# Neighbourhood attention on one core: values stationary in four column tiles, masked projection, and weighing ahead of the transposes

## The chip, the cores and the metric

The kernel runs on one core of a Trainium2 chip. The metric is the time of one execution on the device in microseconds. The profile is of one execution of its own; its times are in microseconds unless marked ns.

## What is computed

An image batch of 8 x 128 channels x 56 x 56 goes through one block: layer norm over channels, attention of every pixel over its 7 x 7 neighbourhood (16 heads of 8 channels, with a bias by relative place), a projection and a residual, then a feed-forward layer in which each pixel uses 2 of 8 experts. The change is in the attention.

```python
q, k, v = (qkv[0] * scale, qkv[1], qkv[2])
...
l = jnp.einsum('bhijd,bhijd->bhij', q, kac) + bias_i[:, :, bj][None]
...
attn = jax.nn.softmax(logits, axis=-1)
...
out = out + attn[..., t, None] * vac
...
out = out.transpose(0, 2, 3, 1, 4).reshape(B, H, W, C)
y = out @ proj_w.T + proj_b
```

## The kernel before, in words

The image is cut into strips of 4 rows, a strip into 14 tiles of 4 x 4 pixels. A tile's 16 queries look at a window of 10 x 10 = 100 keys. Two strips are a pair (56 pairs in the batch), two neighbouring tiles a unit, so a strip has 7 units and a pair 14. A loop `body(I, J, par)` runs over the pairs on every engine; its 14 slots `m` are one unit each. Beside unit `m` of pair J a slot may hold a step of the layer norm and of q, k, v for a pair three ahead (`A_STEPS`: slot 1 mean, 3 variance, 8 spread, 9 q, 10 k, 12 v) and a step of the router for a pair two behind (`R_STEPS`: on TensorE slots 4, 5, 10, on VectorE 5, 6, 7, 9, 11, 13). Nothing but the written order and the semaphores sets what runs when; each engine goes through its own list.

A unit passes through these places, each some slots after the last (`L_T`, `L_V`, `L_P`, `L_H`, `L_F` are those lags):

- `scores` (TensorE, L513): 12 bf16/fp16 matmuls of 100 columns, in two row tiles of 64 rows; waits for `max_done` of the unit before, since there is one pair of score banks.
- `add_bias` (VectorE, L681): four fused additions with a running maximum.
- `exps` (ScalarE, L1060): four exponentials.
- `transposes` (TensorE, L522), 3 slots later: four, of 128 x 100 numbers each; the eviction `t_evict` (ScalarE, L1068) writes `pt`, keys on partitions.
- `weigh` (TensorE, L536), 4 slots later: four fp32 matmuls. The weights (100 keys x 128 query-and-head columns) are stationary, 64 channels of v and a column of ones stream: every one of the 8 heads gets all 64 channels, and the sum of its weights.
- `sums`, `own_head`, `pick` (VectorE, L692, L699, L709), 5 slots later: the reciprocals of the 4 sums, laid out with zeros where the channel is not the head's own, and the product with the 256 weighed numbers.
- `split_l` (GpSimd, L961): the low half of the product, for 16-bit matmuls.
- `fold_heads` (TensorE, L549), once per strip: 28 matmuls that add up the heads' parts and put channels on partitions; `o_evict` (ScalarE, L1075); `proj` (TensorE, L494), one fp32 matmul of 224 columns; `add_res` (VectorE, L717) adds the residual.

`weigh` writes bank 4 or 5 in turn and waits for `om_done` of the unit two before; VectorE's `sums` waits for `av_done`.

Of the kernel before, what the change touches and what calls it, by code (L numbers as in the profile page):

```python
# [22 lines left out]
BF16 = mybir.dt.bfloat16  # L23
# [10 lines left out]
TS = 4  # L34
# [14 lines left out]
VW = 2 * 64 + 1  # L49
# [9 lines left out]
TURN = 128 + NQ + 8 + 128  # L59
# [17 lines left out]
L_T, L_V, L_P, L_H, L_F = 3, 4, 5, 6, 7  # L77
# [5 lines left out]
AVW = 66  # L83

def build(nc, x, qkv_w_t, rpb, proj_w_t, proj_b, w_router, w1, b1, w2, b2, cst, win, cst2, out):
# [9 lines left out]
    with ExitStack() as ctx:  # L96
# [21 lines left out]
        fold = cst_sb[:, 128:128 + NQ]  # L118
        own = cst_sb[:, 128 + NQ:128 + NQ + 8]
        avg = cst_sb[:, 128 + NQ + 8:TURN]  # L120
# [23 lines left out]
        def asb(name, shape, dt=FP32):  # L144
# [69 lines left out]
        om_h = om[:].bitcast(BF16)[:, :, :, :, 1::2]  # L214
# [6 lines left out]
        ps_val = [bank[i][:, 0:4 * AVW].rearrange("p (a k) -> p a k", a=4)[:, :, 0:64] for i in (4, 5)]  # L221
        ps_sum = [bank[i][:, 64:64 + 2 * 2 * AVW].rearrange("p (t c) -> p t c", t=2)[:, :, 0:2] for i in (4, 5)]
        ps_own = [bank[i][:, 320:352].rearrange("p (k h) -> p k h", k=4) for i in (4, 5)]
# [12 lines left out]
        with nc.Block() as block:  # L236
# [34 lines left out]
            FOLD, EVICT, PROJECT = UNITS - 1 + L_F, UNITS + L_F, UNITS + L_F + 1  # L271
# [30 lines left out]
            def _(sp):  # L302
# [66 lines left out]
                def body(I, J, par):  # L369
# [63 lines left out]
            def _(pe):  # L433
# [3 lines left out]
                pe.wait_ge(s["zeroed"], 2)  # L437

# [86 lines left out]
                def weigh(J, m, par):  # L525
# [5 lines left out]
                    if not (isinstance(n, int) and n < 2):  # L531
                        pe.wait_ge(s["om_done"], n - 1)
# [952 lines left out]
```

## Time and profile before

| | us |
|---|---|
| median of 3 runs | 2880.77 |
| lowest to highest | 2880.51 to 2890.62 |
| the profiled execution | 2888.97 |
| its span | 2887.1 |

The span is from the first to the last instruction of the profiled execution. Attention fills it from about 100 to 2090 us; the experts and the final sum follow. A row of the profile gives an engine's or a group's busy time, which is the time in which at least one of its instructions ran; matmuls overlap each other, so the mean of one times the count is more than their busy time. PE is TensorE, PEld its weight loads, DVE VectorE, ACT ScalarE, POOL GpSimd. L with a number is a line of the kernel.

### The profile page before, as it was taken

Reading aid. Unit: us, or ns where it says so; the run is one execution under the profiler, and the core shown is the slowest. Engines: PE = TensorE matmul, PEld = TensorE weight load, DVE = VectorE, ACT = ScalarE, POOL = GpSimd, SP = SyncE. Lnnn points to the kernel's source line nnn. Section 1 sums busy time; section 2 is a strip of 40 time slices with the busy share of each in tenths; the row PEclk is TensorE's granted clock in tenths of the full one; section 3 lists DMA queues with packets and bytes.
Section 4 is the critical chain, followed back from the end, with each engine's and each line's share of the span. In section 5 each row is a group of like instructions: output and inputs, shape, how many; then the busy total and the mean of one; then the engine's idle time right before and its main releaser. Section 6 shows DMA issues by size and latency. Waiting matters only on the chain. (4 is left out here: it accounts for less than half of the span.)

```text
span 2887.1 us, 100193 instructions
## 1 busy us (share of the span) xinstructions
PE 2611.9 (90%) x31450; PEld 2177.2 (75%) x31451; DVE 2207.1 (76%) x11775; ACT 2095.4 (73%) x5724; POOL 1583.7 (55%) x2025
## 2 busy tenths in 40 slices
PE   3789999999999999999999999999939999999733
PEld 2578888888888888888888888888826666677522
DVE  2458888888888888888888888888758888888656
ACT  0358888888888888888888888888837777777500
POOL 2025555555555555555555555556657777777700
PEclk9689999999999999999999999999969999999955
DMA  2476665666666566666656656666475445445398
GB/s 46 105 138 127 130 133 128 134 131 133 132 134 132 130 131 130 130 131 134 132 128 128 129 128 129 133 130 128 108 134 124 116 117 118 114 118 114 91 277 243
DMA packets 713929, 377.36 MB, mean 131 GB/s; under 512 B 422528, under 2 KB 669984, under 8 KB 713504
## 3 DMA queue, kind: packets, MB, share of 16 engines
q1 hardware_dynamic: 660704, 235.97, 44.0%
q10 hardware_dynamic: 24192, 81.67, 8.6%
q0 software_dynamic: 28608, 54.48, 6.3%
q8 instruction: 214, 3.51, 0.6%
q14 instruction: 211, 1.73, 0.2%
HBM read 233.43 MB, written 98.11 MB: 115 GB/s over the span
## 5 line engine op out<-in xcount | busy, mean ns | idle before, releaser
L1060 ACT ACTIVATE pr<-sc,nmx 128x100 f32<-128x100 f32 x3136 | 921.6, 370 | 49.7 <-DVE nmx L681 49.0
L961 POOL TENSOR_TENSOR oml<-om 128x256 f16<-128x256 f32 x784 | 479.9, 612 | 768.2 <-DVE om L709 759.5
L536 PE MATMUL bank<-vwin,pt 100*128 100x65 f32 x6272 | 802.3, 271 | 6.5 <-issue 6.2
L536 PEld LDWEIGHTS bank<-vwin,pt 100*128 100x128 f32 x6272 | 770.5, 194 | 11.6 <-issue 6.8
L681 DVE CUSTOM_DVE_ANT_0 sc<-bank,near 128x100 f32<-128x100 f32 x3136 | 633.6, 257 | 182.9 <-PE bank L513 165.1
L1068 ACT ACTIVATE pt<-bank 100x512 f32<-100x512 f32 x784 | 460.8, 588 | 177.1 <-PE bank L522 168.1
L1404 ACT ACTIVATE work<-bank,b_sb 128x512 f32<-128x512 f32 (+1 forms) x735 | 436.7, 700 | 167.5 <-PE bank L1280 165.7
L1386 POOL DMA_INDIRECT yrows<-ye,meta x420 | 449.7, 1071 | 154.6 <-issue 109.8
L522 PE MATMUL bank<-cst_sb,pr 128*100 128x128 f32 x3136 | 509.9, 286 | 0.0
L929 POOL DMA_INDIRECT xrows<-rows,idx x448 | 433.9, 969 | 114.8 <-issue 74.5
L513 PE MATMUL bank<-kimg,held 64*128 64x100 bf16 (+1 forms) x9408 | 382.6, 214 | 56.8 <-DVE nmx L681 53.6
L513 PEld LDWEIGHTS bank<-kimg,held 64*128 64x128 bf16 (+1 forms) x9408 | 254.0, 95 | 170.0 <-issue 78.1
L1331 DVE TENSOR_TENSOR work<-work 128x512 bf16<-128x512 f32 x420 | 290.2, 691 | 103.4 <-ACT work L1404 93.8
L522 PEld LDWEIGHTS bank<-cst_sb,pr 128*100 128x100 f32 x3136 | 312.3, 129 | 75.3 <-ACT pr L1060 0.3
L709 DVE TENSOR_TENSOR om<-bank,orec 128x256 f32<-128x256 f32 x784 | 332.4, 424 | 26.7
L1280 PE MATMUL bank<-xT,held 128*128 128x512 bf16 x1260 | 291.3, 381 | 49.6 <-DMA xT<-xrows 41.8
L1294 PEld LDWEIGHTS bank<-held,work 128*128 128x128 bf16 x5040 | 290.1, 98 | 24.9 <-issue 0.5
L1294 PE MATMUL bank<-held,work 128*128 x5040 | 298.4, 219 | 0.0
L681 DVE DVE_READ_ACCUMULATOR2_ANT nmx<- 128x1 f32 x3136 | 259.4, 83 | 1.4
L1280 PEld LDWEIGHTS bank<-xT,held 128*128 x1260 | 115.2, 98 | 190.7 <-issue 65.8
L699 DVE TENSOR_TENSOR orec<-bank,rec 128x32 f32<-128x32 f32 x784 | 150.1, 191 | 27.2
L1314 PE MATMUL bank<-cst_sb,ys 112*128 112x112 f32 x224 | 56.5, 407 | 102.7 <-DVE ys L1360 102.7
(132 smaller groups left out, 2990.8 us busy)
## 6 DMA issues: line engine op xcount, KB each, us to landing
vwin<-v_pix SPq DMA_DIRECT2D x1120, 60.5 KB
near<-bias_rows ACTq DMA_DIRECT2D x112, 600.0 KB, 4.8
work<-yrows SPq DMA_DIRECT2D x112, 224.0 KB, 3.9
held<-qring SPq DMA_DIRECT2D x896, 14.0 KB
v_pix<-vrow SPq DMA_DIRECT2D x56, 225.8 KB
xin<-in_x SPq DMA_DIRECT2D x56, 224.0 KB
xres<-in_x SPq DMA_DIRECT2D x112, 112.0 KB
x<-xres SPq DMA_DIRECT2D x112, 112.0 KB
```

Of the source, the lines that this page charges most:

```text
L513: mm = pe.matmul(ps_s[blk][:, t, :], q_, kh_[rows_], start=n == 0, stop=n == 2)
L522: mm = pe.transpose(ps_t[m % 2][0:NKEY, k * 128:(k + 1) * 128], pr[:, ring(m, par), k, :], ident)
L536: mm = pe.matmul(bank[4 + m % 2][:, at:at + 65], pt[:, m % 2, 2 * t + blk, :], vwin[:, st, 2 * u + t, 64 * blk:64 * blk + 65], start=True, ...
L681: i = v.tensor_tensor_reduce(out=sc[:, ring(m, par), k, :], in0=ps_s[k % 2][:, k // 2, :], in1=near[:, st, ct, k, :], scale=-1.0, scalar=- ...
L929: g.indirect_dma_start(out=xrows, out_offset=bass.IndirectOffsetOnAxis(ap=idx[:, par, j, n:n + 1], axis=0), in_=rowsi[:, par, j, n, :], in ...
L961: g.tensor_tensor(oml[:, st, u], om[:, st, u], om_h[:, st, u], ALU.subtract).then_inc(s["oml_done"], 1)
L1060: i = a.activation(pr[:, r, k, :], sc[:, r, k, :], ACT.Exp, bias=nmx[:, r, k:k + 1], scale=-1.0)
L1068: i = a.activation(pt[:, m % 2].rearrange("p a q -> p (a q)"), ps_t[m % 2][0:NKEY, :], ACT.Copy)
L1280: mm = pe.matmul(ps_h[f][:, :], a_[:, w], xT[:, r % XR, part, :], start=n == 0, stop=n == 2)
L1294: mm = pe.matmul(o[:, g * C:(g + 1) * C], a_[:, slot, tok], b_[:, w], start=f == 0 and g == 0 and n == 0, stop=f == FC - 1 and g == 3 and ...
L1386: g.indirect_dma_start(out=yrows, out_offset=bass.IndirectOffsetOnAxis(ap=meta[:, r, q, 1:2].bitcast(U32), axis=0), in_=ye[:, r % XR, q, : ...
L1404: j = a.activation(h[:, slot], ps_h[f][:, :], ACT.Relu, bias=b1_sb[:, bass.ds(e * FC + f, 1)])
```

## The change

The weighing turns round. Now 32 channels of v (4 heads) are stationary, in one of four column tiles of the array, and the 64 weight columns of those 4 heads (4 heads x 16 queries) stream past: 8 matmuls a unit write 32 partitions each, so that channels lie on partitions. Four more, with 32 columns of ones stationary, stream the weights of both tiles and write the sums, repeated over the 32 partitions. `sums` takes the reciprocals of 128 sums per partition, `divide` multiplies 128 weighed numbers by them. Each channel has its own head's result and those of 3 others of its group. `proj` takes the own ones: four fp32 matmuls over 224 columns add up, the h-th with a copy of the projection's weights that is zero but for the channels whose head is the h-th of its group (`proj_g`, made once). `own_head`, `split_l`, `fold_heads` and `o_evict` fall away. The projection stands at slots 6 and 13, where it stood at 1 and 8; `load_res` moves ahead on SP's queue. In each slot TensorE weighs before it transposes.

```diff
-VW = 2 * 64 + 1
+VW = C
...
+GH = 4
...
-L_T, L_V, L_P, L_H, L_F = 3, 4, 5, 6, 7
+L_T, L_V, L_P = 3, 4, 5
...
-        rec = asb("rec", [128, 4])
-        orec = asb("orec", [128, 4, 8])
-        fold_b = asb("fold_b", [128, NQ], BF16)
-        oml = asb("oml", [128, 2, UNITS, 4, 64], FP16)
-        om = asb("om", [128, 2, UNITS, 4, 64])
-        osb = asb("osb", [C, 2, STRIP])
+        ones_k = asb("ones_k", [NKEY, 32])
+        rec = asb("rec", [128, 2 * GH * NQ])
+        on = asb("on", [128, 2, NTILE, GH, NQ])
+        proj_g = asb("proj_g", [C, GH, C])
...
-        ps_val = [bank[i][:, 0:4 * AVW].rearrange("p (a k) -> p a k", a=4)[:, :, 0:64] for i in (4, 5)]
-        ps_sum = [bank[i][:, 64:64 + 2 * 2 * AVW].rearrange("p (t c) -> p t c", t=2)[:, :, 0:2] for i in (4, 5)]
-        ps_own = [bank[i][:, 320:352].rearrange("p (k h) -> p k h", k=4) for i in (4, 5)]
+        ps_val = [bank[i][:, 0:2 * GH * NQ] for i in (4, 5)]
+        ps_sum = [bank[i][:, 2 * GH * NQ:4 * GH * NQ] for i in (4, 5)]
...
-            FOLD, EVICT, PROJECT = UNITS - 1 + L_F, UNITS + L_F, UNITS + L_F + 1
+            PROJECT = UNITS + L_P + 1
...
                     windows(J, 1, tail and J == PAIRS - 1)
+                    load_res(J, 0)
                     if more:
                         spread_q(J + 1, 1 - par)
                     if not early(J, 1):
                         store_x1(J - 1, 1)
-                    load_res(J, 0)
                     if more:
                         windows(J + 1, 0, tail)
                     load_res(J, 1)
...
                 def proj(J, st):
 
-                    pe.wait_ge(s["o_out"], 2 * J + st + 1)
-                    pe.matmul(ps_o, proj_w_sb[:], osb[:, st], start=True, stop=True)\
-                        .then_inc(s["proj_done"], 1)
+                    pe.wait_ge(s["om_done"], UPP * J + UNITS * (st + 1))
+                    if not (isinstance(J, int) and J == 0 and st == 0):
+                        pe.wait_ge(s["proj_out"], 2 * J + st)
+                    if st == 0 and not early(J, 2):
+                        pe.wait_ge(s["r_cap"], J)
+                    for h in range(GH):
+                        mm = pe.matmul(ps_o.rearrange("p (r t c) -> p r t c", r=TS, c=TS), proj_g[:, h, :],
+                                       on[:, st, :, h, :].rearrange("p t (r c) -> p r t c", c=TS),
+                                       start=h == 0, stop=h == GH - 1)
+                    mm.then_inc(s["proj_done"], 1)
...
+                    keys = pt[:, m % 2].rearrange("k (t b) q -> k t (b q)", t=2)
+                    o = bank[4 + m % 2]
                     for t in range(2):
-                        for blk in range(2):
-                            at = (2 * t + blk) * AVW - blk
-                            mm = pe.matmul(bank[4 + m % 2][:, at:at + 65], pt[:, m % 2, 2 * t + blk, :],
-                                           vwin[:, st, 2 * u + t, 64 * blk:64 * blk + 65], start=True, stop=True)
+                        for g in range(4):
+                            mm = pe.matmul(o[32 * g:32 * g + 32, t * 64:t * 64 + 64], vwin[:, st, 2 * u + t, 32 * g:32 * g + 32],
+                                           keys[:, t, 64 * g:64 * g + 64], start=True, stop=True)
+                    for g in range(4):
+                        mm = pe.matmul(o[32 * g:32 * g + 32, 128:256].rearrange("p (t k) -> p t k", t=2), ones_k[:],
+                                       keys[:, :, 64 * g:64 * g + 64], start=True, stop=True)
                     mm.then_inc(s["av_done"], 1)
-
-                def fold_heads(J, st):
-
-                    pe.wait_ge(s["oml_done"], UPP * J + UNITS * (st + 1))
-                    if not (isinstance(J, int) and J == 0 and st == 0):
-                        pe.wait_ge(s["proj_out"], 2 * J + st)
-                    if st == 0 and not early(J, 2):
-                        pe.wait_ge(s["r_cap"], J)
-                    for t in range(NTILE):
-                        for n, part in enumerate((om_h, oml)):
-                            mm = pe.matmul(ps_o[:, t * NQ:(t + 1) * NQ],
-                                           part[:, st, t // 2, 2 * (t % 2):2 * (t % 2) + 2, :].rearrange("p b c -> p (b c)"),
-                                           fold_b[:], start=n == 0, stop=n == 1)
-                    mm.then_inc(s["o_done"], 1)
...
-                            for d, step in ((L_T, transposes), (L_V, weigh)):
+                            for d, step in ((L_V, weigh), (L_T, transposes)):
                                 if reached(J, m, d):
                                     step(*back(J, m, par, d))
...
-                            for d, step in ((FOLD, fold_heads), (PROJECT, proj)):
-                                if strip_ends(J, m, par, d):
-                                    step(*strip_ends(J, m, par, d))
+                            if strip_ends(J, m, par, PROJECT):
+                                proj(*strip_ends(J, m, par, PROJECT))
...
-                v.memset(vrow[:, :, 64:65], 1.0).then_inc(s["pad_zero"], 1)
+                v.memset(ones_k[:], 1.0).then_inc(s["ones_set"], 1)
...
-                v.tensor_copy(fold_b[:], fold)
-                for i in range(2):
-                    v.tensor_copy(ps_own[i], own.unsqueeze(1).to_broadcast([128, 4, 8]))
+                v.wait_ge(s["w_in"], 48)
+                v.tensor_tensor(proj_g[:], proj_w_sb[:].unsqueeze(1).to_broadcast([C, GH, C]),
+                                own.unsqueeze(2).to_broadcast([C, GH, C]), ALU.mult).then_inc(s["split_w"], 1)
...
                     v.wait_ge(s["av_done"], n + 1)
                     if not (isinstance(n, int) and n < 1):
-                        v.wait_ge(s["orec_done"], n)
-                    v.reciprocal(rec[:].rearrange("p (t b) -> p t b", t=2), ps_sum[m % 2]).then_inc(s["rec_done"], 1)
-
-                def own_head(J, m, par):
-                    n = UPP * J + m
-                    v.wait_ge(s["rec_done"], n + 1)
-                    if not (isinstance(n, int) and n < 1):
                         v.wait_ge(s["om_done"], n)
-                    v.tensor_tensor(orec[:], ps_own[m % 2], rec[:].unsqueeze(2).to_broadcast([128, 4, 8]), ALU.mult)\
-                        .then_inc(s["orec_done"], 1)
-
-                def pick(J, m, par):
+                    v.reciprocal(rec[:], ps_sum[m % 2]).then_inc(s["rec_done"], 1)
+
+                def divide(J, m, par):
 
                     n = UPP * J + m
                     st, u = divmod(m, UNITS)
-                    v.wait_ge(s["orec_done"], n + 1)
+                    v.wait_ge(s["rec_done"], n + 1)
                     if u == 0 and not (isinstance(J, int) and J == 0):
-                        v.wait_ge(s["o_done"], 2 * J + st - 1)
-                    v.tensor_tensor(om[:, st, u].rearrange("p a (h d) -> p a h d", d=HD),
-                                    ps_val[m % 2].rearrange("p a (h d) -> p a h d", d=HD),
-                                    orec[:].unsqueeze(3).to_broadcast([128, 4, 8, HD]), ALU.mult).then_inc(s["om_done"], 1)
+                        v.wait_ge(s["proj_done"], 2 * J + st - 1)
+                    v.tensor_tensor(on[:, st, 2 * u:2 * u + 2].rearrange("p t h q -> p (t h q)"), ps_val[m % 2], rec[:],
+                                    ALU.mult).then_inc(s["om_done"], 1)
...
-                                own_head(*old)
-                                pick(*old)
+                                divide(*old)
...
-                def split_l(J, m, par):
-                    n = UPP * J + m
-                    st, u = divmod(m, UNITS)
-                    g.wait_ge(s["om_done"], n + 1)
-                    g.tensor_tensor(oml[:, st, u], om[:, st, u], om_h[:, st, u], ALU.subtract).then_inc(s["oml_done"], 1)
...
-                def o_evict(J, st):
-                    a.wait_ge(s["o_done"], 2 * J + st + 1)
-                    if not (isinstance(J, int) and J == 0):
-                        a.wait_ge(s["proj_done"], 2 * J + st - 1)
-                    a.activation(osb[:, st].rearrange("p (r t c) -> p r t c", r=TS, c=TS),
-                                 ps_o.rearrange("p (t r c) -> p r t c", t=NTILE, r=TS), ACT.Copy)\
-                        .then_inc(s["o_out"], 1)
...
-    own = (p[:, None] // NQ == np.arange(8)).astype(np.float32)
+    own = (p[:, None] // HD % GH == np.arange(GH)).astype(np.float32)
```

TensorE at the slot of the variance (slot 3), before; L513 are the scores, L522 the transposes, L536 the weighing, L461 the variance:

```order
L513 MATMUL bank<-kimg,held 128x100 [waits max_done]
L513 MATMUL bank<-kimg,held 128x100 x11
L522 MATMUL bank<-cst_sb,pr 100x128 [waits th_done,exp_done]
L522 MATMUL bank<-cst_sb,pr 100x128 x3
L536 MATMUL bank<-vwin,pt 128x65 [waits om_done,th_done]
L536 MATMUL bank<-vwin,pt 128x65 x3
L461 MATMUL bank<-cst_sb,sq 112x1 [waits sq_done]
L461 MATMUL bank<-cst_sb,sq 112x1 x3
```

and now (L517 the scores, L541 and L544 the weighing, L526 the transposes, L458 the variance):

```order
L517 MATMUL bank<-kimg,held 128x100 [waits max_done]
L517 MATMUL bank<-kimg,held 128x100 x11
L541 MATMUL bank<-pt,vwin 32x64 [waits om_done,th_done]
L541 MATMUL bank<-pt,vwin 32x64 x7
L544 MATMUL bank<-pt,ones_k 32x128 x4
L526 MATMUL bank<-cst_sb,pr 100x128 [waits th_done,exp_done]
L526 MATMUL bank<-cst_sb,pr 100x128 x3
L458 MATMUL bank<-cst_sb,sq 112x1 [waits sq_done]
L458 MATMUL bank<-cst_sb,sq 112x1 x3
```

The wait for `om_done` now stands right behind the scores, with the transposes and the variance behind it.

VectorE at slot 8, before; L681 is the last of the four bias additions (two rows), L651 the norm's step:

```order
L681 ISA sc,nmx<-bank,near 128x100
L681 ISA nmx 128x1
L692 RECIPROCAL rec<-bank 128x4
L699 TENSOR_TENSOR orec<-bank,rec 128x32
L709 TENSOR_TENSOR om<-bank,orec 128x256
L651 TENSOR_TENSOR xn<-xc,bank 128x448
```

and now (L673, L684, L693 and L643):

```order
L673 ISA sc,nmx<-bank,near 128x100
L673 ISA nmx 128x1
L684 RECIPROCAL rec<-bank 128x128
L693 TENSOR_TENSOR on<-bank,rec 128x128
L643 TENSOR_TENSOR xn<-xc,bank 128x448
```

One instruction is gone, the reciprocal has 128 elements per partition for 4, the product 128 for 256.

TensorE where a strip's projection stands, before (slot 1; the folding is one slot earlier), with L456 the mean and L494 the projection:

```order
L536 MATMUL bank<-vwin,pt 128x65 [waits om_done,th_done]
L536 MATMUL bank<-vwin,pt 128x65 x3
L456 MATMUL bank<-xin,cst_sb 128x448 [waits v_out,x_in]
L494 MATMUL bank<-osb,proj_w_sb 128x224 [waits o_out]
L513 MATMUL bank<-kimg,held 128x100 [waits max_done]
L513 MATMUL bank<-kimg,held 128x100 x11
```

and now (slot 13, with L496 the projection):

```order
L526 MATMUL bank<-cst_sb,pr 100x128 [waits th_done,exp_done]
L526 MATMUL bank<-cst_sb,pr 100x128 x3
L496 MATMUL bank<-on,proj_g 128x224 [waits proj_out,om_done]
L496 MATMUL bank<-on,proj_g 128x224 x3
L517 MATMUL bank<-kimg,held 128x100 [waits max_done,q_exp0,k_out]
L517 MATMUL bank<-kimg,held 128x100 x11
```

The projection reads VectorE's product itself and has four matmuls for one.

## Rows read from the trace of the kernel before

**Rows 1.** The page's first part: busy us (share of the span) x instructions.
```profile
PE 2611.9 (90%) x31450; PEld 2177.2 (75%) x31451; DVE 2207.1 (76%) x11775; ACT 2095.4 (73%) x5724; POOL 1583.7 (55%) x2025
```

**Rows 2.** Windows, 200 to 2000 us: PE, PEld, DVE, ACT, POOL busy; clock, DMA share, GB/s.
```profile
200.00:2000.00 1800.00, 1764.25 (x22737) 1553.14 (x22731) 1477.69 (x9914) 1501.89 (x4547) 1007.63 (x1426) 1.00 0.63 130
```

**Rows 3.** Groups of PE, same window: busy us, mean ns | idle before, releaser.
```profile
L536 PE MATMUL bank<-vwin,pt 100*128 100x65 f32 x5728 | 724.7, 269 | 0.0
...
L549 PE MATMUL bank<-fold_b,om 128*128 128x16 bf16 x1428 | 84.1, 170 | 0.0
...
L494 PE MATMUL bank<-osb,proj_w_sb 128*128 128x224 f32 x204 | 56.1, 357 | 0.0
...
L456 PE MATMUL bank<-xin,cst_sb 128*128 128x448 f32 x100 | 48.5, 566 | 0.0
```

**Rows 4.** Order of time, weight loads: start us, us, instruction, count [idle before].
```profile
1005.31 0.33 PEld L513 LDWEIGHTS bank<-kimg,held 64*128 64x128 bf16 x12 [0.28 <-issue]
1005.73 0.39 PEld L522 LDWEIGHTS bank<-cst_sb,pr 128*100 128x100 f32 x4
1006.10 0.97 PEld L536 LDWEIGHTS bank<-vwin,pt 100*128 100x128 f32 x8
1007.14 0.33 PEld L513 LDWEIGHTS bank<-kimg,held 64*128 64x128 bf16 x12
...
1008.83 0.87 PEld L461 LDWEIGHTS bank<-cst_sb,sq 128*112 128x112 f32 x8
1009.71 0.33 PEld L513 LDWEIGHTS bank<-kimg,held 64*128 64x128 bf16 x12
...
1011.35 0.47 PEld L560 LDWEIGHTS bank<-cst_sb,xt 128*112 128x112 f32 x4
1011.99 0.33 PEld L513 LDWEIGHTS bank<-kimg,held 64*128 64x128 bf16 x12 [0.17 <-issue]
...
1032.11 0.93 PEld L487 LDWEIGHTS bank<-qkv_w_sb,xn 128*112 128x112 f32 x8
1033.18 0.32 PEld L513 LDWEIGHTS bank<-kimg,held 64*128 64x128 bf16 x12
```

**Rows 5.** Order of time, DVE, same columns.
```profile
1005.98 0.26 DVE L681 CUSTOM_DVE_ANT_0 sc<-bank,near 128x100 f32<-128x100 f32 x1
...
1012.67 0.26 DVE L681 CUSTOM_DVE_ANT_0 sc<-bank,near 128x100 f32<-128x100 f32 x1 [0.68 <-PE bank L513]
...
1013.40 0.18 DVE L692 RECIPROCAL rec<-bank 128x4 f32<-128x4 f32 x1
1013.61 0.19 DVE L699 TENSOR_TENSOR orec<-bank,rec 128x32 f32<-128x32 f32 x1
1013.84 0.42 DVE L709 TENSOR_TENSOR om<-bank,orec 128x256 f32<-128x256 f32 x1
1014.18 0.86 DVE L723 BATCH_NORM_STATS2 bns<-xtr 112x6 f32<-112x128 f32 x4
```

**Rows 6.** Groups of DVE, 200 to 2000 us, columns as in rows 3.
```profile
L709 DVE TENSOR_TENSOR om<-bank,orec 128x256 f32<-128x256 f32 x716 | 303.6, 424 | 24.4
...
L692 DVE RECIPROCAL rec<-bank 128x4 f32<-128x4 f32 x716 | 127.3, 178 | 0.4
...
L642 DVE TENSOR_TENSOR xc<-xin,bank 128x448 f32<-128x448 f32 x50 | 31.0, 621 | 23.3 <-PE bank L456 23.3
...
L776 DVE RECIPROCAL rows<-eg 112x4 f32<-112x4 f32 x51 | 9.1, 179 | 4.9
...
L647 DVE TENSOR_SCALAR ve<-bank 112x4 f32<-112x4 f32 x50 | 8.1, 162 | 19.9 <-PE bank L461 19.9
...
L764 DVE COPY cap<-bank 112x8 f32<-112x8 f32 x51 | 8.0, 157 | 0.0
...
L743 DVE TENSOR_TENSOR gap<-top 112x4 f32<-112x4 f32 x51 | 7.4, 145 | 0.0
```

**Rows 7.** The page's costliest groups: the eviction of the transposes.
```profile
L1068 ACT ACTIVATE pt<-bank 100x512 f32<-100x512 f32 x784 | 460.8, 588 | 177.1 <-PE bank L522 168.1
```

More of the change, by code:

```diff
@@ L58 @@
 MASKED = -1.0e30
-TURN = 128 + NQ + 8 + 128
+GH = 4
+TURN = 128 + GH + 128
 GRUN = (GW - 1) * PADW + GW
@@ L117, in build @@
         ident = cst_sb[:, 0:128]
-        fold = cst_sb[:, 128:128 + NQ]
-        own = cst_sb[:, 128 + NQ:128 + NQ + 8]
-        avg = cst_sb[:, 128 + NQ + 8:TURN]
+        own = cst_sb[:, 128:128 + GH]
+        avg = cst_sb[:, 128 + GH:TURN]
         proj_w_sb = sb("proj_w_sb", [C, C])
@@ L437, in _ @@
                 pe.wait_ge(s["zeroed"], 2)
+                pe.wait_ge(s["ones_set"], 1)
+                pe.wait_ge(s["split_w"], 1)
                 pe.wait_ge(s["c_small"], 32)
@@ L605, in body @@
                         if J is not None:
-                            for d, step in ((FOLD, fold_heads), (PROJECT, proj)):
-                                if strip_ends(J, m, par, d):
-                                    step(*strip_ends(J, m, par, d))
+                            if strip_ends(J, m, par, PROJECT):
+                                proj(*strip_ends(J, m, par, PROJECT))
                 pairs(pe, body)
-                for m in range(L_F + 2):
-                    for d, step in ((L_T, transposes), (L_V, weigh)):
+                for m in range(PROJECT - UNITS + 1):
+                    for d, step in ((L_V, weigh), (L_T, transposes)):
                         if m < d:
                             step(*back(PAIRS, m, PAIRS % 2, d))
-                    for d, step in ((FOLD, fold_heads), (PROJECT, proj)):
-                        if strip_ends(PAIRS, m, PAIRS % 2, d):
-                            step(*strip_ends(PAIRS, m, PAIRS % 2, d))
+                    if strip_ends(PAIRS, m, PAIRS % 2, PROJECT):
+                        proj(*strip_ends(PAIRS, m, PAIRS % 2, PROJECT))
                 for Q in (PAIRS - 2, PAIRS - 1):
@@ L826, in _ @@
                 pairs(v, body)
-                for m in range(L_F + 2):
+                for m in range(PROJECT - UNITS + 1):
                     if m < L_P:
@@ L830, in _ @@
                     if m < L_P:
-                        own_head(*back(PAIRS, m, PAIRS % 2, L_P))
-                        pick(*back(PAIRS, m, PAIRS % 2, L_P))
+                        divide(*back(PAIRS, m, PAIRS % 2, L_P))
                     if strip_ends(PAIRS, m, PAIRS % 2, PROJECT):
@@ L979, in _ @@
                 pairs(g, body)
-                for m in range(L_H):
-                    split_l(*back(PAIRS, m, PAIRS % 2, L_H))
                 places_ = sorted(SCATTERS)
@@ L1026, in a_v @@
                     a.wait_ge(s["v_done"], I + 1)
-                    if isinstance(I, int) and I == 0:
-                        a.wait_ge(s["pad_zero"], 2)
-                    else:
+                    if not early(I, 1):
                         a.wait_ge(s["v_store"], 16 * I)
-                    for blk in range(2):
-                        i = a.activation(vrow[:, :, 65 * blk:65 * blk + 64],
-                                         ps_a[0:HALF, :].rearrange("p (n c) -> p n c", n=NROW)[:, :, 64 * blk:64 * blk + 64],
-                                         ACT.Copy)
-                    i.then_inc(s["v_out"], 1)
+                    a.activation(vrow[:].rearrange("p n c -> p (n c)"), ps_a[0:HALF, :], ACT.Copy).then_inc(s["v_out"], 1)
                 def near_bias(J, st):
@@ L1131, in body @@
                                 t_evict(*back(J, m, par, L_T))
-                            if strip_ends(J, m, par, EVICT):
-                                o_evict(*strip_ends(J, m, par, EVICT))
                         if I is not None and m in A_STEPS:
@@ L1143, in _ @@
                 pairs(a, body)
-                for m in range(L_F + 2):
+                for m in range(PROJECT - UNITS + 1):
                     if m < L_T:
@@ L1150, in _ @@
                         a.activation(w1h, stage1[:], ACT.Copy).then_inc(s["split_h"], 1)
-                    if strip_ends(PAIRS, m, PAIRS % 2, EVICT):
-                        o_evict(*strip_ends(PAIRS, m, PAIRS % 2, EVICT))
                 copy_rows(PAIRS - 3, (PAIRS - 3) % 2)
@@ L1420, in constants @@
     ident = np.eye(128)
[L1421 to L1422 removed]
+    own = (p[:, None] // HD % GH == np.arange(GH)).astype(np.float32)
     avg = np.full((128, 128), 1.0 / C)
     turn = (p[:, None] // NQ == p // NQ) & (p[:, None] % NQ == NQ - 1 - p % NQ)
[L1425 removed]
+    cst = np.concatenate([ident, own, avg, turn], 1).astype(np.float32)
     win = np.full((TS, TS, 3, 3, KW, KW), MASKED, np.float32)
```

14 lines of the change are left out of this document (4 added, 10 removed).

## The prediction

> **What bounds the kernel now.** I read the engine shares first, then one even stretch, then its groups of instructions, then pieces in order of time. The shares [rows 1] put TensorE (PE) at 90% of the span, VectorE (DVE) at 76%, ScalarE (ACT) at 73%. The stretch from 200 to 2000 us [rows 2] is attention alone, at the full granted clock: PE is busy 1764 of 1800 us, DVE 1478, ACT 1502. So PE sets the pace, and DVE has 18% to spare. L536, the weighing, has 5728 instructions there [rows 3]; a unit has 4 calls, and an fp32 call is two instructions, so these are 716 units of 2.514 us, 35.2 us for a pair of strips (14 units). There are 56 pairs: one microsecond per pair is 56 us of the total.
>
> A unit on PE [rows 4]: scores from 1005.31 to 1005.73, transposes to 1006.10, weighing to 1007.14, where the next scores start: 0.42, 0.37 and 1.04 us. A unit on DVE [rows 5]: four additions of the bias from 1012.67 to 1013.40 (0.73 us), reciprocal to 1013.61 (0.21), own_head to 1013.84 (0.23), pick to 1014.18 (0.34), 1.51 us in all; the bracket shows that DVE had first waited 0.68 us for PE's scores. The rest of a pair is steps put into single slots: layer norm, q, k and v, and the router.
>
> **The change, part by part.**
> PE loses the old weighing (724.7 us over 716 units, 1.01 each, 14.2 a pair [rows 3]) and the folding (two groups of 1428, 84.1 us each, over 102 strips: 1.65 a strip, 3.3 a pair). It gains a weighing of 12 fp32 calls, 8 over 64 columns and 4 over 128, so 24 loads and matmuls, in four column tiles. No row shows a column tile. One after another, these 1,024 columns would cost 2.2 us, by the fp32 calls over 448 columns (48.5 us over 50 calls, 2.2 ns a column [rows 3]); four abreast, 0.55 us. I take 0.9: the nearest row is the scores', the only matmuls that lie in tiles beside each other, 12 in 0.42 us or 35 ns apiece [rows 4]; 24 of these are 0.84, and I add a little for the change of tiles.
> The projection becomes four accumulating fp32 calls over 224 columns for one. One costs 0.55 us (56.1 us over 102 [rows 3]), four at most 2.2, and at least 1.1 by the 448-column call; I take 1.8, as masked weights have to be loaded each time: 3.6 a pair for 1.1. PE's busy time per pair goes from 34.5 (1764.25 / 716 x 14) to 34.5 - 14.2 - 3.3 - 1.1 + 12.6 + 3.6 = 32.1.
>
> The Trainium skill (TensorEngine Tiling (Array Packing), Tiling Modes) says that tiles work independently and can load weights and multiply in parallel. By that the weighing would take the 0.55 us, DVE's waits below would shrink to about 1.1 us a pair, and the forecast would be some 2,950 us; no row here has four tiles.
>
> DVE is where the change costs. It loses own_head and half of pick: the product now has 128 elements per partition for 256. At the slope between 256 and 448 elements (424 and 621 ns [rows 6], 1.03 ns an element) it takes 0.29, and spaced as pick is (0.08 less), 0.21. But the reciprocal, of 4 elements until now, is of 128, because the sums come out once per query and head, repeated over 32 partitions. That is in no row. Four elements take 178 ns out of PSUM [rows 6]; a plain copy out of PSUM takes 157, a scalar addition out of PSUM 162; the reciprocal out of SBUF takes 179, a subtraction there 145. So four reciprocals cost 16 to 34 ns more than their neighbours. Either that is a fixed start, and further elements cost 1.03 ns each: 178 + 124 x 1.03 = 0.31 us. Or it belongs to the four elements, 4.0 to 8.5 ns each above the usual 1.03: 5.0 to 9.5 ns an element, 0.80 to 1.36 us. I take the copy, the neighbour that does least: 21 / 4 + 1.03 = 6.3 ns, so 178 + 124 x 6.3 = 0.96 us, and 0.99 with the 0.03 us until the product that waits for it. Per unit DVE then has 0.99 + 0.21 for 0.21 + 0.23 + 0.34: 0.42 us more, 5.9 a pair. From 28.9 busy (1477.69 / 716 x 14) it goes to 34.8, with 0.4 of small gaps that stay to 35.2. **That is as much as a whole pair takes now**, and PE's 32.1 hides it no longer.
>
> Nor do the two run free of each other. The weighing in a slot waits for the product of the slot before (om_done: two banks), now as then. From that product PE needs 0.07 (start) + 0.9 + 0.37 + its step + 0.67 (scores until the bias addition, 1005.31 to 1005.98 [rows 4, 5]), so 2.0 us and its step, until DVE can add the next bias but one; DVE needs 0.73 + 0.99 + 0.21 = 1.93 and its own steps. DVE waits wherever PE's step is the longer. Take a_var, 0.88 us (1008.83 to 1009.71 [rows 4]): its result is there 0.07 + 0.9 + 0.37 + 0.88 + 0.1 = 2.3 us after the product, where DVE could begin a_guess after 1.85: 0.5 lost. a_guess is 0.1 long, so DVE is free at 2.4, but the scores come at 2.9: another 0.4. By the same sum r_turn (0.64 [rows 4], in a slot that already began late) loses 0.4; a_mean (0.9), whose result a_center waits for, 0.5; a_v (1.07 [rows 4]) against small router steps of about 0.7, 0.4; the projections, 1.8 each against 1.0 to 1.2 of router steps and add_res, 0.5 and 0.4. Together 3.1 us a pair; at the other steps DVE is the later one. Sum: 35.2 + 3.1 = 38.3 us a pair, 3.1 more than now, **56 x 3.1 = 174 us**.
>
> What costs nothing. Weighing ahead of the transposes: these come 0.9 us later, and then the eviction (0.59 us [rows 7]); the next weighing needs it one slot, 2.7 us, after this one began, so 0.5 us or more of cover is left, and if that were gone the weighing would start late by what is missing. The exponentials behind the eviction on ACT come due three slots later. ACT loses o_evict and POOL the splitting of om, neither of them a bound. On SP's queue load_res moves ahead of the spreading of q and a store of x1, as the projections come two slots earlier; the store it waits for was issued a pair before, and what it is moved past waits for DVE's and PE's events. Rows of v shrink from 129 words to 128. At the start one DVE product of 512 elements (about 0.7 us) stands for smaller copies.
>
> Sum against the profiled execution: 2,889 + 174 = 3,063 us, so 3,060. That execution is 8 us (0.3%) above the median of the runs.
>
> **The rivals.**
> B, faster: the reciprocal's extra is a fixed start. Then DVE's pair is 28.9 + 14 x (0.34 + 0.21 - 0.78) + 0.4 = 26.1, and PE bounds again, with 32.1 and its 2% of gaps, or up to 34 where the old weighing's tail was counted twice: 33.5, 56 x 1.7 less than now, 2,795 us. It decides below 0.74 us for the reciprocal (4.5 ns an element), where the 38.3 falls to 35.2. For it: only four elements were ever timed. Against it: both reciprocals, out of PSUM and out of SBUF, stand above every neighbour.
>
> D, a still dearer reciprocal, by the subtraction's row 9.5 ns an element: 1.36 us, DVE 28.9 + 14 x (1.39 + 0.21 - 0.78) + 0.4 = 40.8; the waits shrink to about 1.3 as PE gets ahead: 42.1, 386 us more than now, 3,275. Against it: that neighbour reads two inputs from another memory. The trace agrees in direction (178 ns against 157); four elements can't settle the size.
>
> C, the column tiles run one after the other: weighing 2.2 us, PE 32.1 + 14 x 1.3 = 50.3, 51.3 with its gaps, 902 us more than now, 3,790. Against it: the scores do better in their tiles.
>
> **How the numbers follow.** Forecast 0.65, D 0.15, B 0.13, C 0.07. The forecast's own bounds: a reciprocal of 0.80 with a weighing of 0.55 gives 33.0 + 3 = 36 a pair, 2,930 us; a weighing of 1.2, or a reciprocal of 1.1, gives up to 3,190. The range 2,910 to 3,300 takes in these and D and leaves out B and C. A measurement of this kernel tells about 0.5%, 14 us, from no change. Faster is most of B, 0.12; same 0.05, from B's edge and the forecast's low end; slower 0.83.
>
> **What would show it.** In the changed profile: the reciprocal at 0.8 to 1.1 us; DVE at 90% or more of the stretch, its idle time at a_var, a_mean, a_v and the projections; PE below 92%, its idle time ended by DVE; weighing 0.9 us from its first load to the transposes; a unit 2.7 us. A reciprocal under 0.7 us, or PE still at 98%, would make the forecast wrong.

## Result and profile after

The changed kernel took 3,056.5 us (median of 4 runs, 3,052.4 to 3,061.0) for 2,882.4 before: a ratio of 1.060, 95% interval 1.057 to 1.063, slower by 174 us. The forecast was 3,060. Over all later comparisons the kernel before had medians of 2,886 to 2,892 us, so differences under 10 us between kernels are not read.

The engine shares and the same stretch as [rows 1] and [rows 2]:

```profile
PE 2514.9 (82%) x41426; PEld 1855.4 (61%) x41531; DVE 2510.8 (82%) x10989; ACT 2092.2 (68%) x5556; POOL 1107.4 (36%) x1241
```
```profile
200.00:2000.00 1800.00, 1543.44 (x29110) 1151.18 (x29108) 1594.10 (x8367) 1366.50 (x4002) 527.08 (x650) 0.97 0.55 120
```

TensorE falls from 1,764 to 1,543 us of 1,800, VectorE rises from 1,478 to 1,594 and is now the fuller one, and the mean granted clock is no longer 1.00. The groups that answer to [rows 3], [rows 6] and [rows 7], from 200 to 2,000 us:

```profile
L684 DVE RECIPROCAL rec<-bank 128x128 f32<-128x128 f32 x652 | 621.2, 953 | 0.3
...
L1033 ACT ACTIVATE pt<-bank 100x512 f32<-100x512 f32 x652 | 385.9, 592 | 362.9 <-PE bank L526 355.6 <-issue 6.9
...
L541 PE MATMUL bank<-pt,vwin 100*32 100x64 f32 x10432 | 286.3, 227 | 228.0 <-DVE on L693 159.1 <-ACT pt L1033 59.6 <-issue 6.6
L544 PE MATMUL bank<-pt,ones_k 100*32 100x128 f32 x5218 | 277.0, 278 | 0.0
...
L693 DVE TENSOR_TENSOR on<-bank,rec 128x128 f32<-128x128 f32 x652 | 190.1, 292 | 22.5
...
L496 PE MATMUL bank<-on,proj_g 128*128 128x224 f32 x744 | 156.2, 353 | 0.0
```

There are 652 units for 716: 2.76 us a unit, 38.65 a pair of strips. TensorE now stands idle for 228 us right before the weighing (0.35 us a unit; before, 0), and ScalarE for 363 us before it evicts the transposes. Pieces in order of time show the first of these: weight loads, and two pieces of VectorE:

```profile
1003.27 0.33 PEld L517 LDWEIGHTS bank<-kimg,held 64*128 64x128 bf16 x12
1004.40 0.30 PEld L541 LDWEIGHTS bank<-pt,vwin 100*32 100x32 f32 x16 [0.80 <-issue]
1004.60 0.21 PEld L544 LDWEIGHTS bank<-pt,ones_k 100*32 100x32 f32 x8
1005.01 0.39 PEld L526 LDWEIGHTS bank<-cst_sb,pr 128*100 128x100 f32 x4 [0.20 <-issue]
```
```profile
1003.01 0.95 DVE L684 RECIPROCAL rec<-bank 128x128 f32<-128x128 f32 x1
1003.99 0.29 DVE L693 TENSOR_TENSOR on<-bank,rec 128x128 f32<-128x128 f32 x1
```

The scores are loaded by 1003.60; the weighing starts only at 1004.40, 0.12 us after VectorE's product ends (1004.28). The transposes, which need nothing of that, stand behind it. The bracket says "issue" here and ScalarE elsewhere; the 0.12 us tells more than the label.

### The profile page after: what moved, and what is told of

Read it like the earlier page. It is cut to its first block and busy times, and to the rows that moved or that the text cites. A ratio compares the mean times of both kernels' runs of the same rounds, so it can differ in the third digit from the quotient of the medians.

```text
span 3055.9 us, 117619 instructions
## 1 busy us (share of the span) xinstructions
PE 2514.9 (82%) x41426; PEld 1855.4 (61%) x41531; DVE 2510.8 (82%) x10989; ACT 2092.2 (68%) x5556; POOL 1107.4 (36%) x1241
## 5 line engine op out<-in xcount | busy, mean ns | idle before, releaser
L684 DVE RECIPROCAL rec<-bank 128x128 f32<-128x128 f32 x784 | 747.0, 953 | 1.2 <-PE bank L544 0.5
L673 DVE CUSTOM_DVE_ANT_0 sc<-bank,near 128x100 f32<-128x100 f32 x3136 | 631.4, 257 | 111.7 <-PE bank L517 89.7
L541 PE MATMUL bank<-pt,vwin 100*32 100x64 f32 x12544 | 348.3, 229 | 269.0 <-DVE on L693 185.8
L526 PE MATMUL bank<-cst_sb,pr 128*100 128x128 f32 x3136 | 529.0, 294 | 0.0
L541 PEld LDWEIGHTS bank<-pt,vwin 100*32 100x32 f32 x12544 | 228.6, 112 | 369.8 <-ACT pt L1033 262.1
L517 PE MATMUL bank<-kimg,held 64*128 64x100 bf16 (+1 forms) x9408 | 389.2, 217 | 55.3 <-DVE nmx L673 50.4
L526 PEld LDWEIGHTS bank<-cst_sb,pr 128*100 128x100 f32 x3136 | 323.2, 132 | 164.6 <-issue 115.4
L517 PEld LDWEIGHTS bank<-kimg,held 64*128 64x128 bf16 (+1 forms) x9408 | 258.6, 96 | 238.7 <-issue 126.7
L544 PE MATMUL bank<-pt,ones_k 100*32 100x128 f32 x6272 | 336.7, 281 | 0.0
L1233 PE MATMUL bank<-xT,held 128*128 128x512 bf16 x1156 | 269.0, 382 | 71.7 <-DMA xT<-xrows 42.3
L673 DVE DVE_READ_ACCUMULATOR2_ANT nmx<- 128x1 f32 x3136 | 260.6, 83 | 0.6 <-issue 0.2
L693 DVE TENSOR_TENSOR on<-bank,rec 128x128 f32<-128x128 f32 x784 | 228.6, 292 | 27.0
L896 POOL TENSOR_TENSOR rs<-ve,powc 112x4 f32<-112x4 f32 x56 | 58.8, 1050 | 455.9 <-ACT nm L1048 455.9
```

What stands on the lines that cost most here:

```text
L517: mm = pe.matmul(ps_s[blk][:, t, :], q_, kh_[rows_], start=n == 0, stop=n == 2)
L526: mm = pe.transpose(ps_t[m % 2][0:NKEY, k * 128:(k + 1) * 128], pr[:, ring(m, par), k, :], ident)
L541: mm = pe.matmul(o[32 * g:32 * g + 32, t * 64:t * 64 + 64], vwin[:, st, 2 * u + t, 32 * g:32 * g + 32], keys[:, t, 64 * g:64 * g + 64], st ...
L673: i = v.tensor_tensor_reduce(out=sc[:, ring(m, par), k, :], in0=ps_s[k % 2][:, k // 2, :], in1=near[:, st, ct, k, :], scale=-1.0, scalar=- ...
L684: v.reciprocal(rec[:], ps_sum[m % 2]).then_inc(s["rec_done"], 1)
L1233: mm = pe.matmul(ps_h[f][:, :], a_[:, w], xT[:, r % XR, part, :], start=n == 0, stop=n == 2)
```

## Experiments

All but one are edits of the changed kernel; the 174 us are to be divided between the wide reciprocal, the order, and the rest of the change. Three dots in a diff stand for lines left out.

**1. Transposes first again.**

```diff
-for d, step in ((L_V, weigh), (L_T, transposes)):
+for d, step in ((L_T, transposes), (L_V, weigh)):
```

> The changed kernel with one part undone: in each slot TensorE transposes before it weighs again, as the kernel before did. Theory (the wide reciprocal makes DVE the bound, the order adds to it): the transposes fill TensorE's wait for the product, the way from a product to the next scores is 0.4 us shorter, DVE's idle time before the scores and the projections' results shrinks and TensorE's clock falls less often; about 1 us a pair less, 2,990 to 3,020 us. Rival (the order is innocent): 3,045 to 3,065. Rival (the order is the main cause): 2,900 or less.

2,936 us (1.015, 1.012 to 1.018), between the theory and the last rival: 120 us come back from two words exchanged (in the loop and in its tail). The order was neither free nor the whole.

```profile
200.00:2000.00 1800.00, 1665.03 (x30807) 1177.50 (x30804) 1674.50 (x8874) 1429.31 (x4237) 557.71 (x689) 1.00 0.57 127
```
```profile
L541 PE MATMUL bank<-pt,vwin 100*32 100x64 f32 x11040 | 297.6, 224 | 69.1 <-DVE on L693 53.3 <-ACT pt L1033 15.7
```

VectorE is 93% full here, and the clock is back at 1.00. TensorE's idle time ahead of the weighing is 69 us for 228.

**2. The old kernel with the weighing first**, the opposite edit in the kernel before.

> The kernel before with that one part of the change alone: weighing ahead of the transposes. Theory: TensorE is the bound there, and the weighing now waits for the eviction of transposes that ended only one set of scores earlier; 0.4 us are lost in each slot without a step of TensorE, 2 us a pair, about 2,990 us. Rival (nothing hangs on the order): within 15 us of 2,882.

3,386 us (3,233 to 3,423 in 4 runs, so no ratio is given): even the fastest is far above theory and rival. The time goes with the mean granted clock: 3,233 us at 0.864, 3,384 and 3,388 at 0.82, 3,423 at 0.807; that the clock is the cause is not shown. Five stretches of 4 us from the run of 3,423 us, columns as in [rows 2]:

```profile
1012.00:1016.00 4.00, 3.62 (x46) 2.96 (x41) 2.52 (x15) 4.00 (x13) 1.63 (x3) 1.00 0.48 114
1016.00:1020.00 4.00, 3.36 (x31) 2.97 (x31) 3.75 (x27) 3.17 (x11) 1.55 (x2) 0.77 0.75 118
1020.00:1024.00 4.00, 4.00 (x29) 3.57 (x29) 0.85 (x7) 1.74 (x6) 2.05 (x4) 0.50 0.57 139
...
1032.00:1036.00 4.00, 4.00 (x25) 2.82 (x24) 1.58 (x9) 1.79 (x4) 1.55 (x2) 0.60 0.06 17
1036.00:1040.00 4.00, 3.74 (x47) 3.33 (x41) 3.36 (x23) 3.44 (x11) 1.67 (x3) 1.00 0.31 86
```

TensorE was idle for 0.38 us of the first 4 and 0.64 of the next 4, in which the clock falls; it stands at half, 1.2 GHz, for some 17 us. Over 200 to 2,000 us its mean is 0.81. Why the old kernel falls there so much more often than the changed one, whose mean is 0.97, stays open. It settles nothing on the changed kernel.

**3. and 4. A copy for the reciprocal; a reciprocal of half the columns.**

```diff
-v.reciprocal(rec[:], ps_sum[m % 2])
+v.tensor_copy(rec[:], ps_sum[m % 2])                                  (3)
...
+v.memset(rec[:], 1.0)                                                 (4, once at the start)
...
+v.reciprocal(rec[:, 0:GH * NQ], ps_sum[m % 2][:, 0:GH * NQ])          (4)
```

Run 3 leaves out the division, run 4 that of one tile of the two.

> The changed kernel with a copy of the 128 sums in the place of their reciprocals (the division is left out, so the sums multiply). Theory (the reciprocal's 0.95 us is what it costs): the copy takes about 0.26 us, DVE loses 9.7 us a pair and TensorE, at 32 to 33.5 us a pair, bounds again: 2,740 to 2,800 us. Rival (the order and the waits between the engines set the pace): 2,950 or more. Rival (the column tiles are dear): 2,880 or more.

> The changed kernel with the reciprocals of one tile of the two (64 of the 128 elements; the other tile is left undivided). Theory: 6.25 ns an element, so 0.55 us for the instruction, DVE 5.6 us a pair less and about level with TensorE: 2,800 to 2,880 us. If the cost were a fixed start, the instruction would still take 0.88 us or more and the time would be 3,020 or more.

The copy: 2,901 us (1.003, 1.000 to 1.006). Half: 2,962 us (1.023, 1.020 to 1.027). Both came out above what theory expected.

```profile
L684 DVE COPY rec<-bank 128x128 f32<-128x128 f32 x704 | 201.2, 286 | 0.5
```
```profile
L685 DVE RECIPROCAL rec<-bank 128x64 f32<-128x64 f32 x683 | 377.4, 553 | 0.4
```

The reciprocal takes 178 ns for 4 elements, 553 for 64 and 953 for 128, one line of 6.25 ns an element. What it takes above a copy, 0.67 us a unit, is worth 156 us. But with that off VectorE the kernel is still no faster than before, though no engine is full in it (TensorE 1,645 us of 1,800, ScalarE 1,462, VectorE 1,319). The time is that of the rival of dear column tiles, but not its reason: the weighing takes 0.61 us in the rows above, less than forecast.

**5. Both edits, transposes first and copy.**

> The changed kernel with both partial edits at once: transposes ahead of the weighing again, and a copy in place of the reciprocal (the division is left out). Apart, the order gave back 120 us (3,056 to 2,936) and the copy 156 us (3,056 to 2,901). Theory: they are two separate costs, so they add: 3,056 - 120 - 156 = 2,780 us, between 2,740 and 2,810, with TensorE at over 95% of the stretch from 200 to 2,000 us. Rival: both free the same wait (the transposes, their eviction and the weighing take turns), so the second gives little after the first: 2,860 to 2,900 us. Rival: the new weighing and projection are themselves as dear as the old ones and the fold: about 2,880 us with TensorE full.

2,859 us (0.986, 0.977 to 0.994), at the lower edge of the first rival (2,860 to 2,900) and far above theory (2,780); TensorE is busy 95% of the stretch. With the copy the order is worth 42 us, with the reciprocal 120: 78 us belong to the two together. So the whole divides: from 2,888 before in this comparison (168 us to the changed kernel), all the rest of the change gives -29 (by the interval between -67 and -16), the reciprocal in place of a copy adds 77 (2,936 less 2,859), the order 42 (2,901 less 2,859), and their meeting 78.

**6. Weighing one unit later**, to give the eviction a slot more.

```diff
-L_T, L_V, L_P = 3, 4, 5
+L_T, L_V, L_P = 3, 5, 6
-PROJECT = UNITS + L_P + 1
+PROJECT = UNITS + L_P
```

> The changed kernel in its own order (weighing ahead of the transposes), with the reciprocal, but with the weighing, and all behind it, one unit later: in a slot TensorE weighs unit n-5 and transposes unit n-3, so the eviction of the transposes has a whole slot more before the weighing waits for it. Theory: the order costs because the weighing stands right behind the eviction that follows the transposes of the slot before, 120 us by the run with the transposes first; one unit more of lag takes that wait away: 2,920 to 2,960 us, and the wait of the weighing for the eviction (219 + 60 us from 200 to 2,000 us) falls below 60 us. Rival: the cost is in the order itself, in that the transposes come late in the slot and ScalarE waits for them with its exponentials behind: 3,030 to 3,060 us, ScalarE's wait for the transposes still about 350 us.

3,045 us (1.050, 1.041 to 1.059): my theory fell. The numbers are those of the rival, ScalarE's idle time before the eviction (358 us) too; run 7 tests it. It is not the eviction, by now two slots old, for which the weighing waits:

```profile
1107.79 0.32 PEld L517 LDWEIGHTS bank<-kimg,held 64*128 64x128 bf16 x12 [0.17 <-issue]
1108.58 0.30 PEld L541 LDWEIGHTS bank<-pt,vwin 100*32 100x32 f32 x16 [0.47 <-ACT pt L1033]
```
```profile
1107.19 0.95 DVE L684 RECIPROCAL rec<-bank 128x128 f32<-128x128 f32 x1
1108.18 0.29 DVE L693 TENSOR_TENSOR on<-bank,rec 128x128 f32<-128x128 f32 x1
```

The label names ScalarE, but the weighing starts 0.11 us after the product, at 1108.47. The division had been moved along with the weighing, so their distance was as before: the right variable was not touched.

**7. The division one unit nearer**, nothing else.

```diff
-L_T, L_V, L_P = 3, 4, 5
+L_T, L_V, L_P = 3, 4, 4
-PROJECT = UNITS + L_P + 1
+PROJECT = UNITS + L_P + 2
```

> The changed kernel, its order and its wide reciprocal as they are, but VectorE divides unit n-4 in a slot, not unit n-5 (the projection stays where it is). Theory, from the run with the weighing one unit later, where the weighing of a unit starts 0.1 us after the division that frees its bank (the product that ends at 1,108.47 us, the weighing's first load at 1,108.58): the order costs because the weighing now stands right behind the scores, and the bank that it writes is freed by a division that VectorE only begins when the biases of the slot before are in, 0.95 + 0.29 us of reciprocal and product against 1.1 us of scores. One unit nearer, that bank is free a whole slot earlier: 2,920 to 2,960 us, as with the transposes first, and the wait of the weighing for the products (159 us from 200 to 2,000 us) falls below 30 us. Rival: the weighing waits for ScalarE's eviction (219 us by the trace), or the late transposes hold ScalarE: 3,030 us or more. Rival: the nearer division makes VectorE wait for the weighing instead: 3,060 to 3,150 us.

2,961 us (1.026, 1.021 to 1.030), at the edge of theory (2,920 to 2,960): 95 us come back with order and reciprocal as they were, and both rivals fall.

```profile
L541 PE MATMUL bank<-pt,vwin 100*32 100x64 f32 x10944 | 300.4, 228 | 78.7 <-ACT pt L1033 72.4
```
```profile
L1033 ACT ACTIVATE pt<-bank 100x512 f32<-100x512 f32 x684 | 403.9, 590 | 282.6 <-PE bank L526 281.9 <-issue 0.5
```

The wait for the products is gone from the weighing's group (159 us before), and the idle time ahead of it falls from 228 to 79 us. This is the cause of most of what the order costs: the weighing writes into a bank that the division of two units earlier must free. With the weighing right behind the scores it comes to that bank 0.37 us sooner, and the transposes queue behind the wait. The clock does not explain the 95 us: its mean is 0.97 here as in the changed kernel. What is left above the run with transposes first (25 us) goes with ScalarE still waiting 283 us for transposes, and with that clock. No run tells these two apart, but the trace speaks for the clock: 28 waits of VectorE behind the router's turn, 36 us in all, lie at half clock, and run 1 has none of them.

**8. to 11. Versions that divide before the transposes.** The sum of a row of exponentials is one number per query and head before the transposes, so 4 reciprocals do; GpSimd, 36% busy, scales the exponentials. Transposes come first, the products with ones go. The lags move with it: division 2 slots behind (`L_N`), transposes 4, weighing 5, copy of the values 6; `r` and `p` are places in rings of buffers.

```diff
-L_T, L_V, L_P = 3, 4, 5
+L_N, L_T, L_V, L_P = 2, 4, 5, 6
...
-v.reciprocal(rec[:], ps_sum[m % 2])
+v.tensor_reduce(tot[:, r], pr[:, p], AX.X, ALU.add)
+v.reciprocal(rec[:, r], tot[:, r])
...
+g.tensor_tensor(pr[:, p], pr[:, p], rec[:, r].unsqueeze(2).to_broadcast([128, 4, NKEY]), ALU.mult)
...
-v.tensor_tensor(on[...], ps_val[m % 2], rec[:], ALU.mult)
+v.tensor_copy(on[...], ps_val[m % 2])
```

> A version that may beat both: transposes first, and the softmax's division ahead of the transposes. VectorE sums the 4 x 100 exponentials of a unit (one reduction) and takes 4 reciprocals instead of 128; GpSimd multiplies the exponentials by them (128 x 400); the weighing drops its four matrix products with ones; VectorE only copies the values out (128 x 128). Lags: divide 2, transpose 4, weigh 5, copy 6 units behind. VectorE per unit, from the run with a copy (1,319 us for 704 units, 1.87 us each): less the product 0.29, plus the reduction (estimate 0.5 us) and a reciprocal of 4 (0.18 us of the kernel before) gives 2.3 us; GpSimd gets 0.9 to 1.0 us a unit more (estimate from its 0.61 us for 256 elements). TensorE falls below its 32.1 us a pair. Theory: TensorE or VectorE bound at 2.3 to 2.45 us a unit, 2,690 to 2,800 us. Rival: GpSimd, with its indirect transfers in the same queue, delivers late, and TensorE waits for it: 2,880 us or more.

> The same with the sums taken by ScalarE as it writes the exponentials (an accumulated output of each of the four instructions), so that VectorE has only the 4 reciprocals and the copy: 1.8 us a unit. Theory, if the accumulation is free for ScalarE: TensorE is the bound, 2,680 to 2,760 us. Rival: the accumulation lengthens each exponential (368 ns) by 100 ns or more, and ScalarE at 2.5 us a unit or more becomes the bound: 2,850 us or more.

The first took 2,862 us (0.986, 0.977 to 0.995), faster than before but above the 2,690 to 2,800 expected. With the sums on ScalarE it took 3,016 (1.039, 1.029 to 1.049), which the rival allows (2,850 or more): the exponentials stay at 371 ns, but each is followed by a reading of the accumulator of 194 ns. ScalarE is busy 1,591 us of 1,800 and the mean clock falls to 0.89; what each of them costs was not told apart.

```profile
L1036 ACT ACTIVATE pr<-sc,nmx 128x100 f32<-128x100 f32 x2651 | 963.7, 371 | 1.2 <-DVE nmx L674 0.7
L1036 ACT ACTIVATION_READ_ACCUMULATOR pr<-sc,nmx 128x1 f32 x2651 | 515.4, 194 | 0.0
```

Two variants of the first followed, the copy of the values one unit nearer, and that copy on ScalarE.

> The version that divides ahead of the transposes (2,862 us), with the copy of the values one unit nearer (5 units behind, not 6). There transposes come first, so that the bank is free in time: theory 2,850 to 2,870 us, no change. If its weighing too waited for the bank, 2,800 us or less.

> The same with the copy of the values on ScalarE, behind the exponentials of the slot. VectorE had 1,617 of 1,800 us there and TensorE 1,610; they take turns over the score banks. VectorE loses 0.26 us of 2.29 us a unit, ScalarE gains about 0.3 us on 2.06 us (estimate, from its eviction of 512 columns at 0.59 us and an exponential of 100 columns at 0.37 us). Theory: VectorE's share was what held the turns, so TensorE rises to over 93%: 2,760 to 2,820 us. Rival: ScalarE at 2.4 us a unit becomes the bound and the time stays at 2,850 to 2,900 us.

2,859 us (0.991, 0.989 to 0.994), no change as expected where the transposes stand first, and 2,900 us (1.003, 1.000 to 1.006), the time of the rival, though ScalarE is not full there either (1,559 us of 1,800). So VectorE's share was not simply what held the version, and what did was not found. In the first of these two one row stood out, as long in run 8 already (2,008 ns):

```profile
L764 DVE TENSOR_TENSOR rows<-rows,eg 112x4 f32<-112x4 f32 x52 | 103.2, 1985 | 1.8
```
```profile
1004.66 2.17 DVE L764 TENSOR_TENSOR rows<-rows,eg 112x4 f32<-112x4 f32 x1
1006.75 0.44 DVE L703 SCALAR_TENSOR_TENSOR xres<-bank,proj_b_sb,xres 128x224 f32<-128x224 f32 x1
```
```profile
1004.81 0.87 POOL L938 TENSOR_TENSOR pr<-pr,rec 128x400 f32<-128x400 f32 x1
1005.62 1.17 POOL L918 TENSOR_TENSOR rows<-xnf,rows 112x512 bf16<-112x512 f32 x1
```

**12. That product on GpSimd**, behind its own long one.

```diff
-v.tensor_tensor(rows[:, par, 1, :, C:C + 1], rows[:, par, 0, :, C:C + 1], eg[:].unsqueeze(2), ALU.mult)
+g.tensor_tensor(rows[:, par, 1, :, C:C + 1], rows[:, par, 0, :, C:C + 1], eg[:].unsqueeze(2), ALU.mult)
```

> The version that divides ahead of the transposes, with the copy 5 units behind (2,859 us), and one product of 112 x 4 moved from VectorE to GpSimd. In that version this product, whose operands are both in SBUF, took VectorE 1,985 ns once a pair, where the changed kernel had 167: in the timeline it starts at 1,004.66 us, while GpSimd runs a 128 x 400 and a 112 x 512 product back to back, and ends as those end. Theory: VectorE is held by GpSimd's long operation there, 2.0 us a pair less the wait, and VectorE and TensorE take turns, so most of it comes back: 56 pairs by 1.2 to 2.0 us, 2,745 to 2,795 us. Rival: that slot has room behind it, and little comes back: 2,830 to 2,860 us. Rival: GpSimd now waits in its own queue for VectorE's reciprocal and the scaling of the next exponentials comes late: over 2,860 us.

2,805 us (0.973, 0.971 to 0.976): 54 us less, 0.96 a pair, between theory and rival. **It is the fastest version, 2.7% under the kernel before and 8% under the changed one.** On GpSimd the product takes 193 ns.

```profile
200.00:2000.00 1800.00, 1645.60 (x27099) 1190.77 (x27098) 1582.95 (x10209) 1523.11 (x4546) 1245.51 (x1534) 0.97 0.60 134
```

No engine is full. TensorE and VectorE still take turns over one set of score banks; that this is what holds the version is not shown.

## Why the prediction was right, and where not

- **The reciprocal** (0.96 us forecast, 6.3 ns an element): 953 ns, 6.25 ns. Taking the excess over the nearest neighbour, 21 ns, as belonging to the four elements gave the right slope. Rivals B (fixed start) and D (9.5 ns) fell by this row. The product: 0.29 forecast, 292 ns.
- **VectorE becomes the bound** (34.8 us busy a pair, 38.3 with its waits): 34.2 busy (1,594 / 652 x 14), 38.65 long. VectorE is at 89% of the stretch, just under the 90 forecast; TensorE at 86%, under 92 as forecast, its longest idle time, ahead of the weighing, ended by VectorE's product.
- **The projection**: 1.8 us forecast; in one place its first load is at 1017.21 and the next work at 1018.93, 1.72. Rival C fell with the weighing.
- **The weighing was mis-sized**: 0.9 us forecast, 0.61 from first load to transposes (1004.40 to 1005.01). The nearest row, the scores at 35 ns apiece, was not the right neighbour. The Trainium skill (TensorEngine Tiling (Array Packing), Tiling Modes) says that tiles work independently, and the trace agrees: the same calls one after another would take 2.2 us by the prediction's estimate. The 0.55 us that it worked out by that rule was nearer.
- **"What costs nothing. Weighing ahead of the transposes" is the step that failed.** It looked at the eviction alone, and that cover did hold: a whole slot more of it bought 11 us (run 6). The order costs 120 us, as run 1 showed. The term of the waits had the true mechanism, "the weighing in a slot waits for the product of the slot before", and even counted the transposes' 0.37 us into the path behind that product; but it took the path for given and did not see that it is the order that puts the transposes there. Run 7 shows that wait to be worth 95 us.
- **So the hit of the total is partly luck.** With the weighing at 0.61 us the prediction's own sum has waits of 1.4 us a pair for 3.1 and gives about 2,970. Without those at half clock the waits at its places came to 1.5: 0.3 at the variance's result, 0.4 before the scores behind it, 0.2 at the mean's, 0.6 at the projections, and none at the router's turn and v. Two waits that the sum put at nothing fill the gap. One is at k's low half, 0.8 us a pair (1.2 in the kernel before). The other is at half clock, where the sum reckoned with the full one: of the 63 us before the scores' bias, 44 are 33 waits of 1.0 to 1.8 us, 15 behind the router's turn and 18 behind v's products. The mean clock over each and the 1.5 us ahead of it was 0.50 to 0.69; at full clock no wait stands at these two places. That is 0.95 us a pair. Both together are 1.7 us a pair, some 97 us in 56 pairs, an estimate. VectorE's waits from 200 to 2,000 us (us in all, times, longest), then one wait at either clock, and the stretch of the second:

```profile
DVE sc L673 <- PE bank L517: 63.2, 80, 1.8
DVE kimg L659 <- ACT kimg L994: 36.9, 46, 0.8
DVE xres L700 <- PE bank L496: 26.3, 46, 0.9
DVE ve L639 <- PE bank L458: 13.2, 46, 0.3
DVE xc L634 <- PE bank L453: 10.4, 43, 0.2
```
```profile
1143.91 0.26 DVE L673 CUSTOM_DVE_ANT_0 sc<-bank,near 128x100 f32<-128x100 f32 x1 [0.41 <-PE bank L517]
...
1147.14 0.26 DVE L673 CUSTOM_DVE_ANT_0 sc<-bank,near 128x100 f32<-128x100 f32 x1 [1.22 <-PE bank L517]
```
```profile
1145.00:1147.20 2.20, 2.20 (x31) 1.70 (x33) 0.94 (x3) 1.67 (x6) 1.74 (x2) 0.50 0.80 117
```

## What to carry to other kernels

When two steps are exchanged in an engine's list, write down every semaphore of both, and ask of each what was done meanwhile in the step that stood ahead: a step that moves up by 0.4 us comes that much sooner to the buffer that another engine has to free. Before a row statistic is widened by a matrix product with ones, look for the place where it is one number per row; the version that divides there took 2,859 us, where the wide reciprocal, with the transposes first too, took 2,936. A sum that hits proves little about its terms: undo them one at a time and in pairs, because two costs that share a wait do not add.

## What the runs showed of the hardware

A VectorE product of 112 x 4 took 167 ns in the changed kernel and 1,985 in run 10: in the rows above it starts at 1004.66 and ends at 1006.83, when GpSimd's second long product ends (1006.79). From 200 to 2,000 us 49 of its 52 end within 0.04 us of the end of a GpSimd product; the other 3, beside which GpSimd ran no product, took 167 ns. The Trainium skill (SBUF — State Buffer, SBUF: two separate sides) says that a VectorE operation with two inputs in SBUF and a GpSimd operation hold a shared pair of ports for a whole instruction, each keeping the other out; the trace agrees, with the addition that two GpSimd instructions back to back held it out through both, though by its record it had started 0.15 us before the first of them.

The granted clock falls to half behind short idle stretches of TensorE and stays there a few us; in the changed kernel, three stretches in a row:

```profile
815.50:817.40 1.90, 1.44 (x44) 1.05 (x42) 1.04 (x3) 1.90 (x6) 0.00 (x0) 1.00 0.67 129
817.40:819.40 2.00, 0.94 (x16) 0.52 (x14) 1.97 (x11) 2.00 (x7) 0.72 (x1) 1.00 0.79 112
819.40:823.20 3.80, 3.48 (x36) 3.12 (x36) 2.98 (x16) 1.35 (x4) 0.76 (x3) 0.55 0.68 142
```

TensorE was busy 2.4 of 3.9 us, then the mean clock was 0.55 for 3.8. In the run with transposes first the stretch from 200 to 2,000 us shows a mean of 1.00, and none of the 33 waits at half clock that the changed kernel has. These 44 us in 46.6 pairs would be some 53 us of the whole, an estimate; no run changes the clock alone.
